# Constants before weight tiles, q and k before LayerNorm, later gates, a third high-part buffer, and a router whose tokens move

### What does this kernel compute?

```python
x = x + 0.5 * ffn0(ln(x))       # silu(gate) * up, weights looked up in a table of 16 values; width 688
x = x + attn0(ln(x))            # 16 heads of 16, causal, ALiBi
x = x + 0.5 * ffn0(ln(x))
x = x + 0.5 * moe(ln(x))        # below
x = x + attn1(ln(x))            # 16 query heads, 4 key heads, rotary positions, causal
x = x + 0.5 * moe(ln(x))

def moe(u):                     # 2 shared and 16 routed experts of width 176, all evaluated
    h = relu(u @ shared_w1 + shared_b1)
    out = u + sum_n(h @ shared_w2) + shared_b2.sum(0)
    scores = sigmoid(u @ centroids.T) + bias
    gating = top 4 of scores, the others 0, divided by their sum
    return out + sum_e gating[e] * (relu(u @ w1[e] + b1[e]) @ w2[e] + b2[e])
```

### What was edited?

It does seven things. (1) Before the first expert stage the constants are loaded ahead of the weight tiles, and their splitting starts three steps later. (2) The router moves the tokens and holds both parts of the centroids still: four products of 32 x 512, a copy by ScalarE, and four small products with `PAIR`, which add the two parts and turn the result to tokens by experts. `PAIR` is made by VectorE. (3) The first batch's gates are transposed at tile 5 instead of tile 3. (4) There are three high-part buffers instead of two, and one more high part is made ahead of the last relu. (5) In batch 0 of both attentions LayerNorm's statistics and normalisation come after the projections. (6) Half of the first quad's q is placed by ScalarE's queue. (7) The second attention's V product has a bank of its own, and its first scores wait for V to be copied out.

```diff
                     act.wait_ge(ms["const"], 4 * 16 * (self.occ + 1))
-                    act.activation(self.ct[:, 0, :, :], self.cr[:], ACT.Copy).then_inc(ms["ct_hi"], 1)
+                    act.activation(self.ct[:, :, 0, :], self.cr[:], ACT.Copy).then_inc(ms["ct_hi"], 1)
                 else:
...
                     dve.wait_ge(ms["ct_hi"], self.occ + 1)
-                    dve.tensor_tensor(self.ct[:, 1, :, :], self.cr[:], self.ct[:, 0, :, :].bitcast(F32),
+                    dve.tensor_tensor(self.ct[:, :, 1, :], self.cr[:], self.ct[:, :, 0, :].bitcast(F32),
                                       ALU.subtract).then_inc(ms["ct_lo"], 1)
...
                     items = [("tile", 0), ("const", 0), ("tile", 1), ("const", 1)] + [("tile", k) for k in range(2, MT)]
-                    steps, n = BATCHES * FT - 2, FT * b + m - 2
+                    steps, n = BATCHES * FT - 5, FT * b + m - 5
                     return items[max(n, 0) * len(items) // steps:max(n + 1, 0) * len(items) // steps]
...
                         sp.wait_ge(a0["x"], 2 * BATCHES)
+                        moe.load_consts(sp)
                         moe.load_tiles(sp, range(MT))
-                        moe.load_consts(sp)
...
                 SC = mb("SC", [P, TT, NR + 8])
+                PAIR = mb("PAIR", [2 * NR, NR])
                 V8 = mb("V8", [P, TT, 8])
...
+
+                def logits_rows(r):
+                    return HF[0:2 * NR, 0, :] if r % BATCHES == 0 else GF[0:2 * NR, r % 2, :]
                 HR = mb("HR", [P, HRN, SEQ])
                 HF = mb("HFM", [P, 2, SEQ])
-                HH = mb("HHM", [P, 2, SEQ], F32R)
+                HH = mb("HHM", [P, 3, SEQ], F32R)
                 HL = mb("HLM", [P, 2, SEQ], F32R)
...
+                    def logits_in(r):
+                        act.wait_ge(ms["logits_t"], r + 1)
+                        act.activation(logits_rows(r), PS[0:2 * NR, 0, :], ACT.Copy).then_inc(ms["logits_in"], 1)
+
...
                                 act.wait_ge(ms["h"], ONE + s * RT + k - ST + 1)
-                            if k >= 2:
-                                act.wait_ge(ms["h_used"], ring(s, MT - 1, k, 2))
+                            if k >= 3:
+                                act.wait_ge(ms["h_used"], ring(s, MT - 1, k, 3))
                             else:
                                 act.wait_ge(y_done, ONE + e * DH)
-                            act.activation(HH[0:w, k % 2, :], h_tile(k), ACT.Copy).then_inc(ms["hh"], 1)
+                            act.activation(HH[0:w, k % 3, :], h_tile(k), ACT.Copy).then_inc(ms["hh"], 1)
...
                                 att.split_hi(act, k // 4)
+                            if k == 0 and b == 0:
+                                logits_in(s)
                             if k == 1 and b == 0:
...
                                 hi(k - HI_LAG)
+                            if k == MT - 1:
+                                hi(k - HI_LAG + 1)
                             relu(k)
-                            if k == ST and b == 0:
+                            if k == ST + 2 and b == 0:
                                 gates_in(s)
...
                             if k == 16 and b < BATCHES - 1:
+                                logits_in(s + 1)
+                            if k == 17 and b < BATCHES - 1:
                                 router(s + 1)
...
                                 gates_in(s + 1)
-                        for k in range(MT - HI_LAG, MT):
+                        for k in range(MT - HI_LAG + 1, MT):
                             hi(k)
...
                             pool.wait_ge(ms["hh"], s * MT + k + 1)
-                            pool.tensor_tensor(HL[0:w, k % 2, :], h_tile(k), HH[0:w, k % 2, :].bitcast(F32),
+                            if k >= 2:
+                                pool.wait_ge(ms["h_used"], ring(s, MT - 1, k, 2))
+                            else:
+                                pool.wait_ge(y_done, ONE + e * DH)
+                            pool.tensor_tensor(HL[0:w, k % 2, :], h_tile(k), HH[0:w, k % 3, :].bitcast(F32),
                                                ALU.subtract).then_inc(ms["hl"], 1)
...
                     dve.wait_ge(ms["const"], CONST * (occ + 1))
-                    dve.wait_ge(ms["zero"], 3 * occ + 3)
+                    dve.wait_ge(ms["zero"], 4 * occ + 3)
+                    dve.tensor_tensor(PAIR[:], IDENT[0:2 * NR, 0:NR], IDENT[0:2 * NR, NR:2 * NR], ALU.add).then_inc(ms["zero"], 1)
...
+                    for f in range(DH):
+                        for x_ in (XH, XL):
+                            mm = pe.matmul(PS[0:2 * NR, 0, :], CT[:, f, :, :], x_[:, par, f, :], start=f == 0 and x_ is XH,
+                                           stop=f == DH - 1 and x_ is XL)
+                    mm.then_inc(ms["logits_t"], 1)
+
+
+                def router_sum(pe, r):
+                    pe.wait_ge(ms["logits_in"], r + 1)
+                    pe.wait_ge(ms["zero"], 4 * occ + 4)
                     for j in range(TT):
-                        tok = slice(j * P, (j + 1) * P)
-                        for f in range(DH):
-                            dst = PS[:, 0, j * NR:(j + 1) * NR]
-                            for n, (x_, c_) in enumerate(((XH, 0), (XL, 0), (XH, 1))):
-                                mm = pe.matmul(dst, x_[:, par, f, tok], CT[:, c_, f, :],
-                                               start=f == 0 and n == 0, stop=f == DH - 1 and n == 2)
+                        mm = pe.matmul(PS[:, 0, j * NR:(j + 1) * NR], logits_rows(r)[:, j * P:(j + 1) * P], PAIR[:], start=True, stop=True)
                     mm.then_inc(ms["logits"], 1)
...
                             pe.wait_ge(ms["hl"], ONE + s * MT + k + 1)
-                            mm = down_product(pe, HH[0:w, k % 2, :], HL[0:w, k % 2, :], W[0:w, mw.slot(k), :, DH * P:],
+                            mm = down_product(pe, HH[0:w, k % 3, :], HL[0:w, k % 2, :], W[0:w, mw.slot(k), :, DH * P:],
                                               k == 0, k == MT - 1, y_done)
...
                                 router(pe, s, par)
-                            if k == ST and b == 0:
+                            if k == ST + 2 and b == 0:
                                 gates_transposed(s)
...
                                 router(pe, s + 1, 1 - par)
+                            if k == 18 and b < BATCHES - 1:
+                                router_sum(pe, s + 1)
+                            if k == 1 and b == 0:
+                                router_sum(pe, s)
                             if k == 22 and b < BATCHES - 1:
...
                             if a == 0:
-                                put(proj_at[n] + 1, 7, "LO", a, n)
+                                put(max(proj_at[n] + 1, -5), 7 if n != 1 else 1, "LO", a, n)
                     for jj in range(NV):
...
+
+                    stats_at, var_at, norm_at, ln_at = (s0 - 8, s0 - 6, s0 - 3, s0 + 2) if a else (-1, 0, 1, 4)
                     for jj in range(2):
-                        put(s0 - 8 + jj, 7, "LN_STATS", a, jj)
-                        put(s0 - 3 + jj, 7, "LN_NORM", a, jj)
-                    put(s0 - 6, 7, "LN_VAR", a)
+                        put(stats_at + (jj if a else 0), 7, "LN_STATS", a, jj)
+                        put(norm_at + jj, 7, "LN_NORM", a, jj)
+                    put(var_at, 7, "LN_VAR", a)
                     for f in range(DH):
-                        put(s0 + 2 + f, 3, "LN_T", a, f)
-                        put(s0 + 2 + f, 6, "LN_HI", a, f)
-                        put(s0 + 3 + f, 0, "LN_LO", a, f)
+                        put(ln_at + f, 3, "LN_T", a, f)
+                        put(ln_at + f, 6, "LN_HI", a, f)
+                        put(ln_at + f + 1, 0, "LN_LO", a, f)
                     for jj in range(2):
...
                 FIRST_BANKS = {("PROJ", 0, n, 0): n for n in range(4)} if first_layer else {
-                    ("PROJ", 0, 1, 0): 1, ("PROJ", 0, 0, 0): 2, ("PROJ", 0, 0, 1): 3}
+                    ("PROJ", 0, 1, 0): 1, ("PROJ", 0, 0, 0): 2, ("PROJ", 0, 0, 1): 3, ("V", 0, 0): 1}
...
                 for x in core:
-                    if x[0] in ("NMT", "LN_T", "V", "PV", "OUT"):
+                    if x[0] in ("NMT", "LN_T", "V", "PV", "OUT") and x not in FIRST_BANKS:
                         turns.append(x)
...
                     if event in FIRST_BANKS:
-                        if first_layer:
+                        if event[0] == "V":
+                            pe.wait_ge(A["rope"], 2)
+                        elif first_layer:
                             pe.wait_ge(fs["h"], ONE + BATCHES * FT)
...
+
+                def place_q(eng, r, half):
+                    heads = slice(4 * r + half, 4 * r + 4, 2)
+                    rows = slice(64 * half + 32 * (r % 2), 64 * half + 32 * (r % 2) + 32)
+                    for r0, src in ((0, QKH), (2 * HD, QKH), (HD, QKL)):
```

(26 more changed lines are left out.)

### Where does the old version spend its time?

One profiled execution on the slowest core, in us unless ns is written; L12 is line 12 of the kernel. 1 busy time (PEld: TensorE's weight loads), 2 busy tenths in 40 slices (PEclk: granted clock), 3 DMA queues, 4 the chain that ended last, 5 costly groups with the idle time before them and its releaser, 6 DMA issues. The chain is left out here.

```text
span 1377.5 us, 20687 instructions
## 1 busy us (share of the span) xinstructions
PE 1290.7 (94%) x7312; PEld 995.8 (72%) x7312; DVE 821.0 (60%) x2241; ACT 627.0 (46%) x1111; POOL 498.4 (36%) x480
## 2 busy tenths in 40 slices
PE   7999889999879999999999988999998999999997
PEld 4688666666558888788887866566665778878785
DVE  8856588888537744343534368888873754343322
ACT  3543245555524544443544423545554654444442
POOL 0244513423022324454434452243301544443443
PEclk9999899999999999999999988999999999999999
DMA  7200434334050013332222324111103322222233
GB/s 189 59 1 1 59 60 71 61 57 70 2 196 0 1 45 94 107 97 78 66 74 69 93 48 110 36 41 30 44 14 130 116 78 65 83 65 82 62 95 97
DMA packets 57303, 94.58 MB, mean 69 GB/s; under 512 B 13328, under 2 KB 18320, under 8 KB 57008
## 3 DMA queue, kind: packets, MB, share of 16 engines
q1 hardware_dynamic: 51792, 84.03, 22.5%
q0 software_dynamic: 5120, 9.12, 4.0%
q10 hardware_dynamic: 288, 0.11, 0.0%
HBM read 70.54 MB, written 2.36 MB: 53 GB/s over the span
## 5 line engine op out<-in xcount | busy, mean ns | idle before, releaser
L1007 POOL TENSOR_TENSOR HLM<-HFM,HHM 128x512 fp32r<-128x512 f32 x176 | 235.4, 1340 | 271.3 <-ACT HHM L978 270.3
L1084 DVE TENSOR_TENSOR HFM<-HR,GB 128x512 f32<-128x512 f32 x176 | 138.2, 789 | 324.3 <-ACT HR L965 157.0
L236 PE MATMUL PS<-W,HHM 128*128 128x512 f32 (+1 forms) x800 | 296.8, 405 | 8.7 <-POOL HLM L1007 8.6
L1507 ACT ACTIVATE PT<-PS 128x512 f32<-128x512 f32 (+1 forms) x352 | 177.5, 557 | 173.2 <-PE PS L1725 136.5
L1578 DVE CUSTOM_DVE_ANT_0 PS<-PS,MKB 128x128 f32<-128x128 f32 (+3 forms) x512 | 233.7, 521 | 20.5 <-PE PS L1691 20.2
L237 PE MATMUL PS<-W,HLM 128*128 128x256 f32 (+1 forms) x800 | 226.5, 283 | 0.0
L965 ACT ACTIVATE HR<-PS,B 128x512 f32<-128x512 f32 (+1 forms) x200 | 137.6, 688 | 146.8 <-PE PS L229 146.0
L236 PEld LDWEIGHTS PS<-W,HHM 128*128 128x128 f32 (+1 forms) x800 | 151.9, 190 | 54.2 <-POOL HLM L1007 17.9
L978 ACT ACTIVATE HHM<-HFM 128x512 fp32r<-128x512 f32 x176 | 111.2, 632 | 134.2 <-PE PS L237 95.6
L227 PE MATMUL PS<-XH,W 128*128 128x512 f32 (+1 forms) x400 | 161.3, 403 | 2.1 <-DVE W L616 1.9
L228 PE MATMUL PS<-XH,W 128*128 128x512 f32 (+1 forms) x400 | 159.5, 399 | 0.0
(11 more groups left out here) (150 smaller groups left out, 2174.3 us busy)
## 6 DMA issues: line engine op xcount, KB each, us to landing
GB<-gates SPq DMA_DIRECT2D x64, 256.0 KB, 3.3
RAW<-in_m_w SPq DMA_DIRECT2D x50, 256.0 KB, 5.6
QZ<-QKH SPq DMA_DIRECT2D x128, 64.0 KB, 2.5
GB<-gates SPq DMA_DIRECT2D x32, 224.0 KB, 3.0
GB<-gates SPq DMA_DIRECT2D x32, 192.0 KB, 2.8
KS<-QKH POOLq DMA_DIRECT2D x80, 64.0 KB, 3.7
GB<-gates SPq DMA_DIRECT2D x32, 160.0 KB, 2.6
QZ<-QKL SPq DMA_DIRECT2D x64, 64.0 KB, 3.7
```

The source lines that it names most:

```text
L236: pe.matmul(PS[:, 4 + j, :].rearrange("p (a n) -> p a n", a=2), h_hi[:, tok], w, start=first, stop=False)
L1007: pool.tensor_tensor(HL[0:w, k % 2, :], h_tile(k), HH[0:w, k % 2, :].bitcast(F32), ALU.subtract).then_inc(ms["hl"], 1)
L1084: dve.tensor_tensor(HF[:, k % 2, :], HR[:, k % HRN, :], GB[:, n % NG, :], ALU.mult).then_inc(ms["h"], 1)
L1507: act.activation(PT[:, m % RING, 0:w], PS[:, st_bank(m), 0:w], ACT.Exp, scale=0.25).then_inc(A["exp"], 1)
```

### How long did it take before?

| | before |
|---|---|
| median of 3 runs | 1380.07 us (1378.11 to 1381.01) |
| profiled execution | 1379.32 us |
| span of its profile | 1377.5 us |
| TensorE busy | 1290.7 us (94%) |
| VectorE busy | 821.0 us (60%) |
| ScalarE busy | 627.0 us (46%) |
| GpSimd busy | 498.4 us (36%) |

### Did it help?

Run time went down by 1.3%.

| | before | after |
|---|---|---|
| median | 1380.54 us (1378.11 to 1381.03) | 1360.96 us (1358.89 to 1362.32) |
| ratio, 95% interval | | 0.9865 (0.9843 to 0.9887) |
| span of the profile | 1377.5 us | 1359.3 us |
| mean granted TensorE clock | 0.973 | 0.979 |
| TensorE busy | 1290.7 us | 1278.4 us |

What follows compares the result with a forecast made beforehand. The prediction took TensorE, 94% busy, as the bound, so only its work and stalls count; -12 - 6 - 4 - 7 + 7 = -22 gave 1358 us, range 1346 to 1369.

Steps and rivals of the forecast that it cites:

- Constants: Second feed-forward stage: loading constants before the 25 weight tiles removes TensorE's 9.2 us stall and keeps the clock up, 3 us more: -12.
- High parts: Near each batch's end a down product waits 1.0 us for a high part after the last relu; waits sum to 8.6: -6.
- Router: Eight routers: 24 short products (2.6 us) become four long (0.9 us) and four small (about 0.5 us): about -9, taken as -7.
- plain-float products: In the eight routers: plain-float products could give back some of the about -9 us, leaving -7.
- Gates: Expert stages: moving gates two tiles back saves 3.2 us, but stalls about 4 us twice and PAIR costs about 2: net +7.
- Attention: Second attention's 4.9 us RA wait shrinks, LayerNorm meeting busy VectorE: -2.5; first attention's 6.0 us wait: -1.5; together -4.
- The strongest rival in the forecast: Plain-float sum costs several us in eight routers, delaying gating and high parts every batch: +32, about 1390 us; slower given 0.03.

### Why was the prediction right in its total, and where it was wrong?

The forecast was 1358 us (1346 to 1369), from five terms that sum to -22 us. The measured time is 1360.96 us, 19.6 us less than before, and the main cause is the first term: the constants' part of the change alone took 14.5 us off. The total is nearer than its parts, which is partly luck. By stages the constants' stage was forecast at -12 and measured at -12.0 us, the two expert stages together at -6 and -8.5, the two attentions together at -4 and +2.0: misses of 2.5 and 6 us that partly cancel.

- **Constants, forecast -12.** Before, ScalarE waited 12.4 us for constants queued behind 25 weight tiles, and TensorE stood still for 9.2 us of it, since GpSimd's low part came late behind ScalarE. With the constants' part of the change alone the kernel took 1365.45 us, 14.5 us less (ratio 0.9898, 0.9867 to 0.9929). The wait was gone, the clock behind it stayed at 1.00 instead of 0.50 and 0.61, and the stage was 12.0 us shorter. The forecast gave all of it to the order of the loads. The part also splits the constants 12 us later, and no run separates the two: by the traces, the copy at its new time (411.2 us) would have met constants in the old order too (landed at 411.4 us), and constants in the new order (395.8 us) would have been in time for the copy at its old time (399.1 us). The Trainium skill, TensorE: Matmul & The Clock Gate, section "What's actually happening", says that "the default state is throttled, and activity releases the throttle". The trace agrees: behind TensorE's 9.2 us stall the granted clock was 0.50, and with TensorE busy throughout it was 1.00.
- **High parts, forecast -6.** Right. The forecast said that down products near each batch's end wait 1.0 us; one of these waits was 1.02 us and the other seven 0.75 us. With three buffers and one earlier high part alone the kernel took 1371.86 us, 6.5 us less by the ratio (0.9953, 0.9934 to 0.9972), and TensorE's waits for low parts fell from 8.6 to 3.5 us. The 5.1 us are the safer number, as the clock fell less often in that execution.
- **Router, forecast -7.** Right in size by luck, with a wrong make-up. With the old router put back into the changed kernel it took 1367.70 us, 6.7 us more, and that kernel is spared the 1.6 us wait for PAIR (the constant matrix that the sum multiplies by), so the router itself is worth about 8 us, a rough number, since other waits and the clock in the attention moved between the two executions as well. The forecast put the sum's four small products at 0.5 us, by four transposes; they took 1.08 us, so that a router fell from 2.59 to 2.00 us, 0.6 us and not 1.2, or 4.7 us in eight. What made up the rest was mostly the clock, which the forecast left out: behind six of the eight old routers in the trace before, and behind three or four of eight in each of three further traces with the old router, the following long products ran at half clock though TensorE never idled, some 1.2 us lost each time; behind none of the eight in each of four traces with the new one. The forecast wrote of "plain-float products" that "could give some back"; they gave back half of the work saved.
- **Gates, forecast +7.** Right in mechanism, a little small. The forecast set 10.2 us from the transposes to the first gated low part against 5.6 us of other TensorE work and expected stalls of about 4 us; they measured 3.98 and 3.81 us. It expected 2 us of wait for PAIR; it was 1.6 us. With the transposes alone moved back to tile 3 the kernel took 1353.65 us, 7.3 us less than with the whole change, so the later gates are a loss and the change is better without them. The forecast's own share for that move was 4 + 4 - 3.2 = 4.8 us, and the waits differ by nearly that, 5.0 us; it left out the half clock behind the two stalls, some 2.6 us.
- **Attention, forecast -4.** This is the step that failed, the only one with the wrong sign: the first attention was forecast at -1.5 and measured +1.9 us. The forecast said that its 6.0 us wait for a placed k would shrink. The first quad's last k part was issued at 159.67 instead of 161.10 us and the first scores still began at 166.1 against 166.4 us, while LayerNorm, put behind the projections, fell among the score maxima on VectorE, and TensorE's waits for those grew from 2.4 to 4.3 us there (150 to 190 us). With the old order put back in the first attention alone, 1.5 of the 1.9 us came back (the transposes of the second quad's score maxima start at 187.5 against 189.0 us). Why a k part issued 1.4 us earlier lands only 0.2 us earlier wasn't tried. The traces show the DMA engines full while it is under way, with a busy share of 1.02 before and 1.10 after from 160 to 166 us, so that another queue or an earlier issue had little to gain; that this is the cause stays open. The second attention was forecast at -2.5; its start is 1.9 us shorter, and putting the old order back there made that start 3.6 us longer, in one execution of each kernel. By the end of that attention those 1.9 us are gone again (+0.1 us over the stage): between 874 and 988 us of the trace before, the lead of the changed kernel shrinks by 2.0 us, with a granted clock of 0.97 after and of 0.99 before. With the old router put back, where this attention is the same, the clock there is 1.00 and the lead grows by 0.9 us over the same stretch, so I take it for the clock's variation between executions.

By stages the traces account for the whole: -12.0 us in the second feed-forward stage, -4.1 and -4.4 in the two expert stages (high parts and router against gates and PAIR), +1.9 up to the end of the first attention and +0.1 in the second are -18.5 us at the start of the last batch's b2 products; the spans differ by 18.2 us.

The strongest rival in the forecast, a sum so dear that gating and high parts run late in every batch, didn't come about: apart from the two stalls, TensorE's waits for low parts sum to 2.2 us over both expert stages.

### What carries over to other kernels?

Look at who waits for the last small load in a queue behind bulk weights: here a single in-order wait of ScalarE passed through GpSimd and stopped TensorE for 9.2 us, plus some 3 us of lower clock. Loading the small constants first and using them later removed it; by the traces either would have gone most of the way, and this wasn't tried apart. Before moving a step later to hide its wait, add up the whole chain that hangs on it: the transposes' move was to save a wait of 3.2 us (2.7 us in two pieces with the new router) and exposed 4 us twice, because only 5.6 us of work stood between them and a result 10.2 us away. A new order has to be priced on each stage by itself: the same LayerNorm order gained 3.6 us at the start of one attention and lost 1.5 us in the other.

### What did the runs show of the hardware?

- Short products can be followed by a lower clock without any idle time. Behind 24 products of 16 columns the granted clock fell to 0.66 to 0.68 of 2.4 GHz over 5 us windows, with long products 0.43 instead of 0.23 us apart, which is the 1.2 GHz level for part of the window: in six of eight places in one execution, in three or four of eight in three others. Behind four 512-column products it was 1.00 in eight of eight in each of four executions.
- The four small plain float32 products of the sum, 16 columns each, show as eight records and take 0.27 us each, where the 16-column fp32r products of the old router took 0.11 us each (2.59 / 24).
- A VectorE cast of 128 x 64 elements took 1.17 us while GpSimd worked and 0.20 us when it didn't.
- While the DMA engines were full, a transfer issued earlier landed hardly earlier: from 160 to 166 us, with a busy share of 1.02 in one trace and 1.10 in the other, the part of k issued at 161.10 us let the first scores start at 166.4 us, and the one issued at 159.67 us at 166.1 us.
